# A vision layer with routed experts: the last image's projection and router and the class tokens move into the block that converts the expert weights

### What is the reference?

```python
h = relu(x[..., 0] @ W0.T) * (x[..., 0] @ W1.T) @ Wo.T      # token stage
h = concat([cls_tok for each image, h], axis=1)             # 513 rows an image
h = h + attn(layernorm(h))      # 16 heads; each linear layer quantizes weights to {-1,0,1}/scale and rows to 8 bits
x2 = layernorm(h)
probs = softmax(x2 @ gate_w)    # 8 experts
w, idx = top_k(probs, 2); w = w / sum(w)
y_e = (silu(x2 @ gate_up_w[e][:, :512]) * (x2 @ gate_up_w[e][:, 512:])) @ down_w[e]
return h + sum_k w_k * y_{idx_k}
```

### Which lines change?

The last step (X of image 15) leaves the first block. It runs as `closing(body, hook)` at the head of the second block, and hooks inside the body put other work at fixed slots: ScalarE's high parts of experts 0, 1, 2 at slots 0, 10, 36, VectorE's low parts of experts 0 and 1 at slots 4 and 24, and that of expert 2 after the class tokens' payload. The class tokens get buffers of their own, their norm stands at slots 25 to 32 and 40, and the read-back is split: 15 rows from `out` at the start of the block, the last row straight from `h2c`. The first three experts' weights are loaded during the attention of image 15 into staging buffers that reuse the token stage's weights and tiles; the fourth has a slot of its own (four slots instead of three) and is loaded at the start of the second block, the others after the body. The waits for the stores of h2, h2c and x2 move to GpSimd, ahead of the gathers, and the semaphores of the open step aren't cleared at the boundary.

```diff
-        for i in range(first + 2 * pairs, images + 2):
+        for i in range(first + 2 * pairs, images + 1):
             fixed(i)
+    def closing(body, hook):
+        body(*[At(images + 1 + o, None, o == -2) for o in (2, 1, 0, -1, -2)], hook)
+    def weights_in(eng, e, to):
+        k = 2 * F * DC
+        eng.dma_start(to[:, 0:k].rearrange("p (c n) -> p c n", c=DC),
+                      gate_up_w[e * D:(e + 1) * D, :].rearrange("(c p) n -> p c n", p=128)).then_inc(s(w_sem(e)), 16)
+        eng.dma_start(to[:, k:W_ROWS * D].rearrange("p (c n) -> p c n", c=FC),
+                      down_w[e * F:(e + 1) * F, :].rearrange("(c p) n -> p c n", p=128)).then_inc(s(w_sem(e)), 16)
...
# SyncE, body
+                    if hook:
+                        sp.dma_start(hwc[images - 1:images, 0, :], h2c[:, :]).then_inc(s("cls_back"), 16)
...
+                if g == 1 and C.ok and C.n is None and C.v == images - 1:
+                    sp.wait_ge(s("pe_up"), EC * images)
...
+                    sp.wait_ge(s("h_stored"), 16 * images)
+                    for e in range(EARLY):
+                        weights_in(sp, e, staging[:, e, :])
...
-        if stage == CLASS_TOKENS:
+        if stage == CLOSE:
             crow = out.rearrange("(b q) n -> b q n", q=SEQ)[:, 0, :]
-            sp.dma_start(hw[0:images, 0, :], crow).then_inc(s("cls_back"), 16)
+            sp.dma_start(hwc[0:images - 1, 0, :], crow[0:images - 1, :]).then_inc(s("cls_back"), 16)
+            hook(0)
+            closing(body, hook)
             sp.wait_ge(s("act_x2_c"), 1)
...
# ScalarE, body
+                    if hook and at in (0, 10, 36):
+                        hook((0, 10, 36).index(at))
...
# GpSimd
-            pool.wait_ge(s("scattered"), 16 * 2 * TB * images)
+            pool.wait_ge(s("scattered"), 16 * 2 * TB * (images - 1))
...
# VectorE, body
+                    if hook and at in (4, 24):
+                        hook(at // 24)
+                    if hook and at in (25, 27):
...
+        if stage == CLOSE:
+            closing(body, hook)
+            router(one, "_c", 1, images)
+            weights(one, "_c", 1, images)
+            payload(one, "_c", 1, images, cst[0:images, C_CROW:C_CROW + 1])
+            hook(2)
...
# second block
-    STAGES = 3
+    STAGES = 4
...
+        class_sync(sp, load)
+        for e in range(STAGES, E):
+            sp.wait_ge(w_high, 2 * (e - STAGES + 1))
+            sp.wait_ge(w_low, 2 * (e - STAGES + 1))
+            weights_in(sp, e, stage_of(e))
         sp.wait_ge(class_sem("table_set"), 2)
-        sp.wait_ge(class_sem("scattered"), 32)
+        sp.wait_ge(class_sem("scattered"), 16 * 2 * (TB * images + 1))
...
+        class_scalar(act, high)
+        for e in range(3, E):
+            high(e)
...
+        class_vector(dve, low)
+        table_program(dve)
+        for e in range(3, E):
+            low(e)
```

More of the change, by code:

```diff
@@ L3 @@
 from contextlib import ExitStack
+import math
 F32 = mybir.dt.float32
@@ L37 @@
 MAGIC = 1.5 * 2.0 ** 23
+EARLY = 3
+OPEN = """h2_stored x2_stored h2c_stored hw_in pool_qi2 pe_xq2 pe_xqc act_xq2 act_xqc pe_y pe_yc dve_h2 dve_h2c dve_aqo
+    dve_chain_n3 dve_ve3 pool_r3 dve_nb3 act_x2 pe_x2t act_x2t pe_lg dve_lg dve_masked dve_chain_r dve_e act_e dve_picked pe_rk
+    dve_rk dve_chain_u dve_chain_s dve_sl dve_row dve_rows dve_pay scattered w_early""".split()
+W_ROWS = DC * 2 * F // D + FC
 GATE_AT = (11, 15, 18, 34)
@@ L92, in constants, with __init__ @@
     return c
+class Part:
+    def __init__(self, keep, x, nt, np_):
+        new = lambda name, shape, dt=F32: keep(name + x, shape, dt)
+        self.bn3 = new("bn3", [128, nt, 6])
+        self.mv3 = new("mv3", [128, nt, 2])
+        self.ve3 = new("ve3", [128, nt])
+        self.rstd3 = new("rstd3", [128, nt])
+        self.nb3 = new("nb3", [128, nt])
+        self.x2_t = new("x2_t", [128, DC, nt * np_])
+        self.lg = new("lg", [128, nt, E])
+        self.rtmp = new("rtmp", [128, nt, E])
+        self.m1 = new("m1", [128, nt])
+        self.m2 = new("m2", [128, nt])
+        self.ix = new("ix", [128, nt])
+        self.oh = new("oh", [128, 2, nt, E])
+        self.picked = new("picked", [128, nt, E], BF16)
+        self.e21 = new("e21", [128, nt])
+        self.e21e = new("e21e", [128, nt])
+        self.wts = new("wts", [128, 2, nt])
+        self.pos = new("pos", [128, nt, E])
+        self.slot = new("slot", [128, 2, nt])
+        self.slot_i = new("slot_i", [128, 2, nt], I32)
+        self.pay = new("pay", [128, 2, nt, 2], I32)
 class At:
@@ L176, in token_phase, with view @@
     hw = keep("hw", [128, TB, D])
[L177 to L181, removed]
-    x2 = keep("x2", [128, TB, D])
[L183 to L197, removed]
+    x2 = keep("x2", [128, TB, D])
+    sets = {"": Part(keep, "", TB, 128), "_c": Part(keep, "_c", 1, images)}
+    hwc = keep("hwc", [128, 1, D])
+    x2c = keep("x2c", [128, 1, D])
+    row = keep("row", [128, TB])
+    wq_int = keep("wq_int", [128, 4, DC, D], BF16)
+    wo_cls = keep("wo_cls", [64, NG, D], BF16)
+    id_bf = keep("id_bf", [128, 128], BF16)
+    cls_row = keep("cls_row", [1, D])
+    aqo = keep("aqo", [128, TB + 1])
+    qi2 = keep("qi2", [128, TB, D], BF16)
+    qic = keep("qic", [NG, GH * HD], BF16)
+    xq2 = keep("xq2", [128, DC, S], BF16)
+    xqc = keep("xqc", [64, NG], BF16)
+    h2c = keep("h2c", [1, D])
+    staging = keep("staging", [128, EARLY, W_ROWS * D])
+    early = staging[:, :, :].rearrange("p k n -> p (k n)")
+    def view(at, *shape):
+        flat = early[:, at:at + math.prod(shape)]
+        return flat.rearrange("p (a n) -> p a n", n=shape[-1]) if len(shape) == 2 else \
+            flat.rearrange("p (a b n) -> p a b n", b=shape[1], n=shape[2])
+    w0, w1, wo = view(0, DC, DE), view(DC * DE, DC, DE), view(2 * DC * DE, EC, D)
+    xt = view(3 * DC * DE, 2, DC, S)
+    relu = view(5 * DC * DE, 2, S)
+    hid = view(6 * DC * DE, EC, S)
+    h_sb = view(8 * DC * DE, TB, D)
     run = keep("run", [128, E])
@@ L221, in token_phase @@
     w_fac = sb("w_fac", [128, 4])
-    cls_row = sb("cls_row", [1, D])
     cls_norm = sb("cls_norm", [1, D])
@@ L313, in token_phase @@
     comb2 = sb("comb2", [128, TB + 1])
[L314 to L321, removed]
     zero_row = sb("zero_row", [1, D])
@@ L330, in token_phase @@
     d0, d1, d2 = banks[5:8]
+    bank_of = {"": d2, "_c": banks[3]}
+    px = sets[""]
     b16 = lambda bank: bank[:, :].bitcast(BF16)
@@ L363, in in_slot, with sync_program @@
         return st, tg, mt
-    def sync_program(sp, stage):
+    def sync_program(sp, stage, hook=None):
         if stage == SETUP:
@@ L458, in sync_program, with tensor_program @@
             steps(sp, body)
-            sp.wait_ge(s("h2c_stored"), 16 * images)
-            sp.wait_ge(s("h2_stored"), 16 * images)
-            sp.wait_ge(s("x2_stored"), 16 * images)
+            sp.wait_ge(s("h2c_stored"), 16 * (images - 1))
             sp.wait_ge(s("h_stored"), 16 * images)
             sp.wait_ge(s("parts_stored"), 16 * 4 * len(PARTS) * images)
-        if stage == CLASS_TOKENS:
+        if stage == CLOSE:
             crow = out.rearrange("(b q) n -> b q n", q=SEQ)[:, 0, :]
-            sp.dma_start(hw[0:images, 0, :], crow).then_inc(s("cls_back"), 16)
+            sp.dma_start(hwc[0:images - 1, 0, :], crow[0:images - 1, :]).then_inc(s("cls_back"), 16)
+            hook(0)
+            closing(body, hook)
             sp.wait_ge(s("act_x2_c"), 1)
-            sp.dma_start(x2_dram[0:tokens, :].rearrange("(b q) n -> b q n", q=SEQ)[:, 0, :], x2[0:images, 0, :]) \
+            sp.dma_start(x2_dram[0:tokens, :].rearrange("(b q) n -> b q n", q=SEQ)[:, 0, :], x2c[0:images, 0, :]) \
                 .then_inc(s("x2c_stored"), 16)
-            sp.wait_ge(s("x2c_stored"), 16)
-    def tensor_program(pe, stage):
+    def tensor_program(pe, stage, hook=None):
         mm, tr = nc.tensor.matmul, nc.tensor.transpose
@@ L523, in pv, with body @@
             last.then_inc(s("pe_pv"), 1)
-        def body(T, P, C, W, X):
+        def body(T, P, C, W, X, hook=None):
             for g in range(NG):
@@ L770, in body @@
                         mm(d0[:, 0:2], ones[0:NG, :], st2c[:, :], start=False, stop=True).then_inc(s("pe_w1"), 1)
+                    if hook and at == 40:
+                        pe.wait_ge(s("act_x2_c"), 1)
+                        for c in range(DC):
+                            tr(banks[1 + c][:, 0:images], x2c[0:images, 0, blk(c)], cst[0:images, C_ID:C_ID + images]) \
+                                .then_inc(s("pe_x2t_c"), 1)
+                        logits(At(0), 1, images, "_c", [])
                     if W.ok and at == 56:
@@ L784, in logits @@
         def logits(b, nt, np_, x, free):
+            q, bank = sets[x], bank_of[x]
             wait(pe, s("act_x2t" + x), DC, b, DC)
@@ L789, in logits @@
                 for c in range(DC):
-                    last = mm(d2[0:np_, t * E:(t + 1) * E], x2_t[:, c, t * 128:t * 128 + np_], gate_sb[:, c, :],
```

(124 more changed lines are left out.)

96 lines of the change are left out of this document (41 added, 55 removed).

### Where does the old version spend its time?

How to read it: one execution, slowest core, us unless ns; L and a number is a source line. 1 busy time by engine, 2 the same in 40 slices (tenths; PEclk the granted TensorE clock), 3 DMA queues, 4 the chain that set the end, 5 groups by cost and what they waited for, 6 DMA issues and landing times. The chain is left out here.

```text
span 2302.2 us, 49649 instructions
## 1 busy us (share of the span) xinstructions
PE 2008.1 (87%) x13312; PEld 1151.8 (50%) x13329; DVE 1532.5 (67%) x4076; ACT 1266.3 (55%) x2792; POOL 924.0 (40%) x958
## 2 busy tenths in 40 slices
PE   4799999999998998989999998883139999999997
PEld 2343444443444444444344443321038898888885
DVE  4477887877877787788787888873264444444443
ACT  0246666665665665656566567662144555544553
POOL 2222233423433244233342343332236666666653
PEclk9799999999999999999899999996569999999999
DMA  2412322322232223233232322310244443333341
GB/s 85 105 56 70 95 76 78 90 79 73 84 79 85 77 68 97 67 84 87 59 97 67 89 75 79 79 43 28 96 162 66 65 64 62 61 62 62 63 59 22
DMA packets 171885, 172.29 MB, mean 75 GB/s; under 512 B 30786, under 2 KB 160404, under 8 KB 171668
## 3 DMA queue, kind: packets, MB, share of 16 engines
q1 hardware_dynamic: 141396, 134.87, 20.4%
q0 software_dynamic: 30272, 34.80, 9.5%
HBM read 100.70 MB, written 68.99 MB: 74 GB/s over the span
## 5 line engine op out<-in xcount | busy, mean ns | idle before, releaser
L1183 DVE TENSOR_REDUCE mxs<-bank 128x1 f32<-128x512 f32 x1024 | 698.6, 686 | 251.2 <-PE bank L503 239.4
L833 ACT ACTIVATE pt<-bank 128x512 f32<-128x512 f32 x1024 | 586.1, 592 | 277.0 <-PE bank L512 272.3
L503 PE MATMUL bank<-ks,qs 96*128 96x512 bf16 x1024 | 399.1, 391 | 72.0 <-DVE mxs L1183 53.9
L512 PE MATMUL bank<-qs,ks 99*128 99x512 bf16 x1024 | 394.7, 387 | 4.4 <-ACT pt L833 3.8
L1792 PE MATMUL bank<-xh,gu_h 128*128 128x256 bf16 (+1 forms) x1152 | 308.9, 268 | 3.8 <-issue 1.9
L1792 PE MATMUL bank<-xl,gu_h 128*128 128x256 bf16 (+1 forms) x1152 | 307.7, 267 | 0.0
L1792 PE MATMUL bank<-xh,gu_l 128*128 128x256 bf16 (+1 forms) x1152 | 307.7, 267 | 0.0
L1752 POOL DMA_INDIRECT out<-y_sb,ids x136 | 217.2, 1597 | 202.1 <-ACT y_sb L1843 177.6
L521 PE MATMUL bank<-pt,v_sb 128*32 128x512 f32 x2048 | 278.9, 617 | 0.0
L503 PEld LDWEIGHTS bank<-ks,qs 96*128 96x128 bf16 x1024 | 104.1, 102 | 338.8 <-DVE mxs L1183 212.5
L1900 DVE TENSOR_TENSOR hid_e<-bank,act_g 128x256 f32<-128x256 f32 (+1 forms) x288 | 117.1, 407 | 169.0 <-PE bank L1792 159.0
(11 more groups left out here) (290 smaller groups left out, 3432.1 us busy)
## 6 DMA issues: line engine op xcount, KB each, us to landing
qs<-qk_dram SPq DMA_DIRECT2D x128, 128.0 KB, 2.6
ks<-qk_dram SPq DMA_DIRECT2D x64, 192.0 KB, 3.3
xt<-x_t SPq DMA_DIRECT2D x16, 512.0 KB, 4.4
h_dram<-h_sb SPq DMA_DIRECT2D x16, 512.0 KB, 4.1
qs<-qk_dram SPq DMA_DIRECT2D x128, 64.0 KB, 2.2
ks<-qk_dram SPq DMA_DIRECT2D x64, 128.0 KB, 3.3
hw<-h_dram SPq DMA_DIRECT2D x16, 512.0 KB, 4.1
out<-hw SPq DMA_DIRECT2D x16, 512.0 KB, 3.0
```

Of the source, the lines that this page charges most:

```text
L503: mm(score[u % 2][:, :], qs[0:QK, h, blk(t)], ks[0:QK, h, :], start=True, stop=True) \
L512: mm(scoret[u % 2][:, :], ks[0:QK + MROWS, h, blk(t)], qs[0:QK + MROWS, h, :], start=True, stop=True).then_inc(s("pe_st"), 1)
L833: f(pt[:, t % 2, j, :], scoret[u % 2][:, :], ACT.Exp).then_inc(s("act_exp"), 1)
L1183: v.reduce_max(mxs[:, t, g * GH + j:g * GH + j + 1], score[u % 2][:, :], AX.X).then_inc(s("dve_mx"), 1)
```

### How long did it take before?

| | |
|---|---|
| time, median of 3 | 2311.74 us (2303.79 to 2311.91) |
| profiled execution | 2304.04 us, span 2302.2 us |
| PE busy | 2008.1 us (87%) |
| DVE busy | 1532.5 us (67%) |
| ACT busy | 1266.3 us (55%) |
| POOL busy | 924.0 us (40%) |
| stretch 1600 to 1700 us | PE busy 11.2 of 100 us, DVE 46.1, ACT 28.2, POOL 23.8 |
| DMA in 1625:1650, 1650:1675, 1675:1700 | 117, 177, 218 GB/s |
| granted TensorE clock from 1575 to 1700 us | 0.50 to 0.51 of full speed |

### What happened to the run time?

Run time went down by 1.5%.

The kernel after the change takes 2272.88 us (median of 4, 2268.99 to 2274.29) against 2307.97 us for the kernel before, run beside it: ratio 0.985, 95% interval 0.9827 to 0.9874.

A forecast was written before the change was run, and what follows sets the result against it. The prediction took a serial tail, not one busy engine, as the bound; chain, class router, conversions, table and row fetch put the first transpose at 1671 instead of 1702.91, 32 us earlier, giving 2278 us, between 2266 and 2291.

The forecast's parts named there:

- the class tokens' router: Behind the last image's chain at the second block's head: some 22 short VectorE instructions, estimated to add about 4 us.
- a serial tail: From the last image's projection to the first transpose: dependent steps follow each other, TensorE almost idle until 1702.91.
- image 15's chain with the first conversion: Last image's step, now opening the second block: 23.5 us plus about 3 us for a conversion in front, ending at 1634.
- the third conversion: VectorE's conversion of a third expert's weights, after the class tokens' router and before the table: 3.4 us.
- the table: Building the table of tiles, after the third conversion and before the last five: 8.2 us.
- five conversions: VectorE's conversions of the remaining five experts' weights after the table: 5 x 3.4 = 17 us, ending at 1667.
- 4 us to the first transpose: After the last conversion: the row fetch, held until then, adds 4 us up to TensorE's first transpose at 1671.
- VectorE and no longer the loads: End of the weights' conversion stage: VectorE, not the weight loads, would set when it ends; no separate size.
- 6.9 us from the last scatter's end to the second block: Block boundary, moved ahead of the last image's chain: expected to cost 6.9 us as before, from 1633.91 to 1640.81.
- the loop would end at the same time: End of the last image's quantization: kept at 1600.45, so that the second block would begin at 1607.4.
- the held gather: GpSimd's row fetch before the first transpose: expected to be held until VectorE's conversions end, then 4 us.
- The way to end slower: Early weights (4.7 MB) stall attention some 20 us, conversions and scatters hold each other another 20: about 2320 us; slower 0.03.

### Why was the prediction right, and where it was not?

The prediction was 2278 us (2266 to 2291), and the kernel took 2272.88. It forecast TensorE's first transpose of gathered rows 32 us earlier; in the traces it comes 31.5 us earlier, and the profiled executions are 30.9 us apart. The medians are 35.1 us apart: the prediction started from 2311.7 us, the median of three runs of the kernel before, and with a fourth run it is 2307.97.

**The main cause.** Between the loop and the experts nothing but waiting was removed: from the end of the last image's quantization to the first transpose of gathered rows 102.46 us became 65.71. Most of it is serial waiting on VectorE's path. The class rows' read-back had stood in SyncE's queue behind 4.7 MB of weights: with that one transfer moved to the front, the kernel before the change lost 11.9 us of this stretch. The last image's scatters had to land before the boundary: with VectorE made to wait for them again, ahead of the class tokens' router, the changed kernel needed 12.8 us more. The conversions beside the projection (high and low parts of the first three experts' weights, two of the three in the gaps of the last step) are worth 4.1 us: with all of VectorE's put behind the class tokens' payload, the stretch from the second block's start to the first transpose grew by only that. With the first three experts' loads moved back into the block on top of that, the sixteenth class row stood behind them and the stretch grew by another 3.3 us. The prediction gave the wait for the read-back no price: its sum has only the class tokens' router in it, and the time came out because the wait was indeed gone from the path.

**Right: what bounds the stretch, and the sum of its terms.** The prediction saw a serial tail and not a busy engine. It had image 15's chain with the first conversion at 26.5 us (25.8 measured), the class tokens' router at 4 (4.28), the third conversion at 3.4 (3.26), the table at 8.2 (8.45), five conversions at 17 (16.76) and 4 us to the first transpose (4.29). It also said that VectorE and no longer the loads would pace the conversions: before, VectorE idled 2.13 and 0.62 us for ScalarE's high parts of the last two experts, which had waited for loads; after, the ten low parts follow each other without a gap. In the trace of the kernel before:

```profile
1691.90 1.91 ACT L1831 ACTIVATE gu_h<-gu_in 128x2048 bf16<-128x2048 f32 x1 [7.06 <-DMA dn_in<-down_w]
...
1693.84 2.29 DVE L1886 TENSOR_TENSOR gu_l<-gu_in,gu_h 128x2048 bf16<-128x2048 f32 x1 [2.13 <-ACT gu_h L1831]
...
1697.90 2.29 DVE L1886 TENSOR_TENSOR gu_l<-gu_in,gu_h 128x2048 bf16<-128x2048 f32 x1 [0.62 <-ACT gu_h L1831]
```

**Mis-sized: the boundary.** The prediction carried over 6.9 us from the last scatter's end to the second block. It takes 2.86 us now. The 6.9 us very likely held the landing of that scatter, which took 3.26 us where one instruction of VectorE was made to wait for it (this was not taken away by itself); after the change the scatters in front of the boundary are those of the image before, and they end 3.5 us before the quantization does.

**Wrong: that the loop would end at the same time.** It ended 5.24 us later in the profile. That is not the early weights: 3.66 us of it stood already at the first image's quantization (266.44 against 262.78 us) and 4.18 us at the fourteenth's, before these loads. Over the time in which they moved (265 GB/s in the 25 us from 1500, 58 before) the next image's quantization followed by 72.20 us against 72.15, and the last image's by 58.69 us; without early loads that last distance was 57.68 before the change, 59.72 with only the read-back moved and 60.11 with the loads back in the block. These three ended the loop at 1600.45, 1606.78 and 1609.28, and the kernels with early loads between 1600.29 and 1608.33, so this is how far the loop's end varies from execution to execution. The two misses, 4.0 us too long and 5.2 us too short, nearly cancelled by luck; the sum came out closer than its terms.

**Half right: the held gather, and what sets the end.** The prediction held GpSimd's row fetch until the conversions ended, and took VectorE's last conversion as the end of the stage. The gather did take 6.88 us and ended 0.9 us behind the last conversion. But what counts is VectorE's gaplessness and not its end: with the last expert's two conversions computed twice and a small gap between the copies, the gather came through earlier and the first transpose did not move (62.51 us from the block's start against 62.85). With a wait ahead of each of the ten low parts and no work less, the gather took 1.00 us, the first transpose came after 58.04 us, and the kernel took 2268.29 us. So in the changed kernel the chain goes over the gather, and the hold costs it about 4.8 us of the stretch; how much of it reaches the kernel's time is not settled, as the intervals of the two ratios to the kernel before overlap (0.9791 to 0.9857 against 0.9827 to 0.9874). The trace also shows what starts the gather: SyncE issues the list loads at 1655.87, in program order behind the last expert's weights, which wait for expert 3's low part (until 1653.77). The four experts' conversions after that, 13 us, fit the forecast's sum only because the gather was held until their end.

**The way to end slower** was that the early loads would stall attention and the conversions and scatters hold each other up for 20 us each. The first did not show in any run. Of the second, one scatter took 3.17 us instead of 0.96 beside two conversions, off the path.

**What stays open.** In the trace before, one gather came through after 2.58 us between two conversions that followed each other without a gap. What decides whether GpSimd gets in at such a joint is not settled by these runs. The pieces do not add up to the whole one by one either: the runs were made from two different kernels, and the rest of the 36.75 us (the class tokens' norm and logits in gaps, the shorter boundary, no stalls for loads) is read from the traces and was not taken away by itself.

### What carries over to other kernels?

Where the engines do almost nothing, follow the one serial path through the stretch and ask of each wait whether its end is needed there. A few short rows behind megabytes in the same queue cost 11.9 us here, and a wait for scatters which only later work needs cost 12.8: both were larger than the overlap of real work, 4.1. When a term of the forecast spans a boundary, look at what had to land in it before you carry it to another place.

### What did the runs show of the hardware that I had not expected?

The prediction had expected GpSimd's indirect gather to be held by back-to-back subtractions on VectorE, but not that a short gap lets it in: 6.88 us with conversions that overlap by 0.07 us, 1.00 us with gaps of 0.1 us between them. A wait of VectorE on its own last instruction, which adds about 0.17 us to each of ten conversions, made the stretch 4.8 us shorter.
